# A paged-attention and LoRA kernel: one gather of 4 KB rows a step instead of four of 1 KB, unused matmuls at the start, and row numbers computed later

**Profile.** The page is one execution under the profiler, slowest core; times in us unless marked ns, Lnnn a source line. Parts: engine busy times, 40 slices in busy tenths (PEclk is TensorE's granted clock), DMA queues, the critical chain, the costliest instruction groups (busy, mean ns, idle before and its releaser), DMA issues.

```text
span 1190.3 us, 19890 instructions
## 1 busy us (share of the span) xinstructions
PE 1157.3 (97%) x6864; PEld 1015.2 (85%) x6864; DVE 931.2 (78%) x2294; ACT 758.3 (64%) x2017; POOL 886.9 (75%) x957
## 2 busy tenths in 40 slices
PE   7789999999999999999999999999999999999997
PEld 4568888888888888888888888888888888888886
DVE  6678778878778878787788787887787877887875
ACT  3356657756667666666677566676666756775763
POOL 6677778777787778877787777877778777877751
PEclk9799999999999999999999999999999999999999
DMA  5232112210122011121021101220112210011100
GB/s 198 84 115 82 36 32 76 66 42 23 32 89 66 25 37 40 68 71 36 28 80 49 59 20 36 89 63 27 37 30 77 72 36 26 29 36 54 37 28 27
DMA packets 19770, 64.20 MB, mean 54 GB/s; under 512 B 5203, under 2 KB 5459, under 8 KB 17622
## 3 DMA queue, kind: packets, MB, share of 16 engines
q0 software_dynamic: 12800, 34.10, 9.7%
q1 hardware_dynamic: 6726, 28.58, 6.6%
q10 hardware_dynamic: 144, 0.26, 0.1%
HBM read 60.82 MB, written 2.10 MB: 53 GB/s over the span
## 4 chain that ended last, share of the span: by engine, by line
PE 78%; POOL 13%; DVE 4%; issue 2%; DMA 1%; ACT 1%; POOLq 0%; SPq 0%; DVEq 0%; ACTq 0%
PE ps_s L406 10%; PE ps_r L260 10%; PE ps_r L261 10%; PE ps_r L262 10%; PE ps_o L260 6%; PE ps_o L261 6%; PE ps_o L262 6%; PE ps_s L261 5%; PE ps_s L262 5%; PE ps_s L260 5%; POOL prob L902 4%; POOL kv_raw L884 3%; PE ps_r L368 2%; PE ps_r L375 2%; POOL wqkv_lo L924 2%
## 5 line engine op out<-in xcount | busy, mean ns | idle before, releaser
L902 POOL TENSOR_SCALAR prob<-prob,inv_sum 128x640 f32<-128x640 f32 x256 | 247.9, 974 | 147.8 <-DVE inv_sum L791 147.8
L780 DVE CUSTOM_DVE_ANT_0 prob<-ps_s,mask 128x640 f32<-128x640 f32 x256 | 209.6, 819 | 172.9 <-PE ps_s L262 172.9
L884 POOL DMA_INDIRECT kv_raw<-kv,idx x256 | 259.3, 1013 | 85.4 <-issue 81.1
L562 ACT ACTIVATE prob<-prob,neg_max,rs 128x640 f32<-128x640 f32 x256 | 236.6, 924 | 104.1 <-DVE neg_max L786 93.1
L571 ACT ACTIVATE pT_hi<-ps_s 128x512 fp32r<-128x512 f32 x256 | 139.0, 597 | 138.5 <-PE ps_s L406 138.5
L260 PE MATMUL ps_r<-wqkv_hi,x1T_hi 128*128 128x512 f32 (+1 forms) x512 | 179.8, 351 | 0.0
L406 PEld LDWEIGHTS ps_s<-eye,prob 128*128 128x128 f32 x1280 | 147.4, 141 | 31.8 <-POOL prob L902 14.0
L406 PE MATMUL ps_s<-eye,prob 128*128 128x128 f32 x1280 | 164.7, 273 | 9.8 <-POOL prob L902 9.6
L262 PE MATMUL ps_r<-wqkv_hi,x1T_lo 128*128 128x512 f32 (+1 forms) x512 | 174.1, 340 | 0.0
L261 PE MATMUL ps_r<-wqkv_lo,x1T_hi 128*128 128x512 f32 (+1 forms) x512 | 173.2, 338 | 0.0
L666 DVE TENSOR_TENSOR pT_lo<-ps_s,pT_hi 128x512 fp32r<-128x512 f32 x256 | 164.2, 683 | 5.8 <-ACT pT_hi L571 1.7
(11 more groups left out here) (159 smaller groups left out, 2686.3 us busy)
## 6 DMA issues: line engine op xcount, KB each, us to landing
wqkv_raw<-wqkv SPq DMA_DIRECT2D x8, 1536.0 KB, 7.0
wo_raw<-wo SPq DMA_DIRECT2D x8, 1024.0 KB, 4.8
kv_raw<-kv,idx POOLq DMA_INDIRECT x256, 2.8
out<-acc SPq DMA_DIRECT2D x8, 256.0 KB, 2.1
wo_raw<-WT SPq DMA_DIRECT2D x4, 256.0 KB, 4.6
acc<-x SPq DMA_DIRECT2D x1, 1024.0 KB, 5.6
acc<-x SPq DMA_DIRECT2D x4, 256.0 KB, 3.9
acc<-xT SPq DMA_DIRECT2D x3, 256.0 KB, 5.1
```

Source lines behind the costliest of these rows:

```text
L562: nc.scalar.activation(prob[:, h], prob[:, h], ACT.Exp, scale=rs[:, b % 2, h:h + 1], bias=neg_max[:, h:h + 1], accum_out=row_sum[:, h:h + ...
L780: v.tensor_tensor_reduce(out=prob[:, h].rearrange("p (a n) -> p a n", a=2), in0=ps_s[:, 2 * (h % 2):2 * (h % 2) + 2, 0:NH], in1=mask[:, b] ...
L884: q.indirect_dma_start(out=kv_raw[:, b % 2, t], out_offset=None, in_=kv, in_offset=bass.IndirectOffsetOnAxis(ap=idx[:, n:n + 1], axis=0)). ...
L902: q.tensor_scalar(prob[:, h], prob[:, h], inv_sum[:, h:h + 1], 1.0, ALU.mult, ALU.mult).then_inc(prob_ready, 1)
```

**Starting point.**

- median of 3 runs: 1192.55 us (1182.31 to 1193.59)
- the profiled execution: time, span: 1192.08 us, 1190.3 us
- granted TensorE clock, mean: 0.994
- busy: PE, DVE, ACT, POOL: 97%, 78%, 64%, 75% of the span
- TensorE idle from 150 to 900 us: 5.6 us of 750
- first matmul; spacing of the 512-column matmuls from 8.3 to 10.9 us, and from 11.5 us: 7.74 us; 0.43 us; 0.23 us
- a VectorE operation on 128x8 or 128x32 elements at the start: 0.18 to 0.25 us
- VectorE: angles done; masks of batches 0 to 3; idle from 57.97 us: 23.4 us; 55.5 to 58.0 us; 3.37 us

**Task.**

```python
B, T, IN_F, R, SCALING = 8, 128, 512, 16, 2          # LoRA linear, residual
x = x + einsum('bti,oi->bto', x, W) + b + (x @ lora_As[adapter]) @ lora_Bs[adapter] * SCALING
D, HQ, HK, PAGES, PSIZE, NPP = 128, 32, 8, 64, 32, 16 # attention with a paged cache, residual
q, k, v = x @ Wq.T, x @ Wk.T, x @ Wv.T                # 32 query heads, 8 key/value heads
q, k = rope(rmsnorm(q, q_norm_w), pos), rope(rmsnorm(k, k_norm_w), pos)   # pos = seqlens[:, None] + arange(S)
kc = k_cache[block_table].reshape(bsz, 512, HK, D)    # 16 pages of 32 rows for each batch
vc = v_cache[block_table].reshape(bsz, 512, HK, D)
valid = arange(512)[None] < seqlens[:, None]          # the 128 new keys are always valid
scores = where(valid, q @ concat(kc, k).T / sqrt(D), -1e30)
x = x + (softmax(scores) @ concat(vc, v)).reshape(bsz, S, HQ * D) @ Wo.T
```

**Patch.** Cached keys are taken in quads. A gather names one quad number per partition, and one indirect DMA brings four consecutive cache rows (4 KB) to it; so a partition holds keys in another order, and the masks are made from key positions permuted likewise (in `wo_raw`, four copies, once). Which page a partition reads now depends on its place, and 12 small VectorE operations (`quad_pages`) compute it, placed behind the splits of the linear weights. The LoRA row numbers are released without waiting for the cache's. TensorE begins with 14 matmuls whose result nobody reads.

```diff
@@ constants and buffers @@
+QUADS = PSIZE // CT
+PGRP = P // PSIZE
+WARM = 14
-        idx_f = sb("idx_f", [P, B * CT])
-        idx = sb("idx", [P, B * CT], I32)
+        idx_f = sb("idx_f", [P, B])
+        idx = sb("idx", [P, B], I32)
...
+        key_pos = wo_raw[:, 0]
+        kv_quads = kv.rearrange("(r t) n -> r (t n)", t=CT)
@@ gathered @@
-            return (a - b) * (8 * CT) + (b // 2 + 1) * (16 * CT)
+            return (a - b) * 8 + (b // 2 + 1) * 16
@@ tensor, start @@
+            pe.wait_ge(ones_ready, 1)
+            for n in range(WARM):
+                pe.matmul(ps_o[:, 0:P], h_b[:, 0], h_b[:, 0], start=True, stop=True)
             for b in range(EARLY):
                 linear(b)
@@ vector @@
+            def quad_pages():
+
+                pages = table_f.rearrange("p (b t) -> p b t", t=CT)
+                v.tensor_tensor(table_diff[:], pages[:, :, 1:CT], pages[:, :, 0:CT - 1], ALU.subtract).then_inc(quad_step, 1)
+                for t in range(1, CT):
+                    v.tensor_scalar(quad_ge[:, t - 1:t], part_in_page, float(t * QUADS), None, ALU.is_ge).then_inc(quad_step, 1)
+                dve.wait_ge(quad_step, CT)
+                for t in range(1, CT):
+                    v.scalar_tensor_tensor(out=idx_f[:], in0=table_diff[:, :, t - 1], scalar=quad_ge[:, t - 1:t],
+                                           in1=pages[:, :, 0] if t == 1 else idx_f[:], op0=ALU.mult, op1=ALU.add).then_inc(quad_step, 1)
+                    v.scalar_tensor_tensor(out=quad[:], in0=quad_ge[:, t - 1:t], scalar=-float(QUADS),
+                                           in1=part_in_page if t == 1 else quad[:], op0=ALU.mult, op1=ALU.add).then_inc(quad_step, 1)
+                    dve.wait_ge(quad_step, CT + 2 * t)
+                v.tensor_scalar(idx_f[:], idx_f[:], float(QUADS), quad[:], ALU.mult, ALU.add).then_inc(quad_step, 1)
+                dve.wait_ge(quad_step, 3 * CT - 1)
+                v.tensor_copy(idx[:], idx_f[:]).then_inc(kv_idx_ready, 1)
...
-            then(v.tensor_scalar(b_idx[:], adapter_f, float(R), part, ALU.mult, ALU.add))
-            then(v.tensor_scalar(idx_f[:], table_f, float(PSIZE), part_in_page, ALU.mult, ALU.add))
-            v.tensor_copy(idx[:], idx_f[:]).then_inc(idx_ready, 1)
+            v.tensor_scalar(b_idx[:], adapter_f, float(R), part, ALU.mult, ALU.add).then_inc(idx_ready, 1)
...
             split_xT(1)
+            quad_pages()
@@ masks @@
-                dve.wait_ge(keys_in, 16)
+                if batches[0] == 0:
+                    dve.wait_ge(keys_in, 16)
+                    for t in range(CT):
+                        v.tensor_copy(key_pos[:, t * P:(t + 1) * P].rearrange("p (i t r) -> p i t r", i=PGRP, t=CT),
+                                      key_t.rearrange("p (t i r q) -> p i t r q", t=CT, i=PGRP, q=CT)[:, :, :, :, t]).then_inc(pos_permuted, 1)
+                    dve.wait_ge(pos_permuted, CT)
                 for b in batches:
-                    then(v.tensor_scalar(mask[:, b, 0:L], key_t, seq_f[:, b:b + 1], MASKED, ALU.is_ge, ALU.mult))
+                    then(v.tensor_scalar(mask[:, b, 0:L], key_pos, seq_f[:, b:b + 1], MASKED, ALU.is_ge, ALU.mult))
@@ gpsimd @@
             def gather(b):
 
-                for t in range(CT):
-                    n = b * CT + t
-                    q.indirect_dma_start(out=kv_raw[:, b % 2, t], out_offset=None, in_=kv,
-                                         in_offset=bass.IndirectOffsetOnAxis(ap=idx[:, n:n + 1], axis=0)).then_inc(kv_in[b % 2], 16)
+                q.indirect_dma_start(out=kv_raw[:, b % 2].rearrange("p t n -> p (t n)"), out_offset=None, in_=kv_quads,
+                                     in_offset=bass.IndirectOffsetOnAxis(ap=idx[:, b:b + 1], axis=0)).then_inc(kv_in[b % 2], 16)
...
+            pool.wait_ge(kv_idx_ready, 1)
             gather(0)
...
-                            q.tensor_scalar(idx_f[:], idx_f[:], float(PAGES * PSIZE), 1.0, ALU.add, ALU.mult).then_inc(idx_step, 1)
+                            q.tensor_scalar(idx_f[:], idx_f[:], float(PAGES * QUADS), 1.0, ALU.add, ALU.mult).then_inc(idx_step, 1)
```

More of the change, by code:

```diff
@@ L90, in cond_resid_kernel @@
         eye = sb("eye", [P, P])
-        idx_f = sb("idx_f", [P, B * CT])
-        idx = sb("idx", [P, B * CT], I32)
+        idx_f = sb("idx_f", [P, B])
+        idx = sb("idx", [P, B], I32)
+        table_diff = sb("table_diff", [P, B, CT - 1])
+        quad_ge = sb("quad_ge", [P, CT - 1])
+        quad = sb("quad", [P, 1])
         minus_half = sb("minus_half", [P, 1 + REP])
@@ L186, in cond_resid_kernel @@
         idx_ready = sem("idx_ready")
+        quad_step = sem("quad_step")
+        kv_idx_ready = sem("kv_idx_ready")
+        pos_permuted = sem("pos_permuted")
         ones_ready = sem("ones_ready")
```

**Effect.** The kernel now needs 1.2% less time.

The changed kernel takes 1176.20 us (median of 14 runs, 1166.89 to 1176.89), the kernel before in the same runs 1190.77 us (1181.53 to 1193.59). The ratio is 0.9882, with a 95% interval of 0.9862 to 0.9903: 1.2% faster. Nine of the 14 executions of before took 1190.5 to 1193.6 us and five 1181.5 to 1184.8 us; 13 of the changed kernel took 1174.9 to 1176.9 us at a mean granted clock of 0.994 to 0.996 and one 1166.89 us at 0.999, which is why the interval is as wide as it is.

What follows compares the result with a forecast made beforehand. The prediction took TensorE to bound the kernel in its steady part. Its terms, 9.5 + 2.6 + 0.4 - 0.5, made 12 us, from 1192.55 to about 1180.5 us, 8 times in 10 between 1172 and 1188.

Steps and rivals of the forecast that it cites:

- The long steps: Seven steps where GpSimd also splits the next qkv weights: three gathers fewer gain 7 to 11 us, likeliest 9.5.
- The first attention step: TensorE's wait there for the gathered cache falls by 1.6 us; a long GpSimd queue behind it gives perhaps 1 us.
- The start: Ahead of the first attention step: the qkv weights' transfer sets the stage's end, so earlier work there gains nothing.
- The unused matmuls: At the kernel's beginning: can raise the clock before 7.7 us, at most some 1.5 us on TensorE, but gain nothing.
- The earlier LoRA row numbers: In the start-up stage: LoRA row numbers come out two operations sooner, gaining 0.4 us.
- The costs: Row numbers (about 2.5 us on VectorE) and permuted key positions (about 1 us), mostly in idle time: 0.5 us lost.
- The ordinary steps: In 56 or so of 64 steps nobody waits for GpSimd's freed 3.7 us, so nearly all is worth nothing.

Runs made afterwards that it cites:

- start of the change alone: The kernel before, still with four gathers a step, plus only the 14 unused matmuls and the moved row numbers: 1191.46 us against 1191.49 us, ratio 1.0005.

**Why the time fell by 1.2%: gathers issued in seven of 64 steps.**

The prediction said 1180.5 us (1172 to 1188) and, at even odds, more than 1% faster; measured were 1176.2 us after 1190.8 us. It counted 12 us, and the traces show 16 us, the medians 14.6 us. Term by term:

**The long steps, put at 9.5 us: right in kind, a little small.** The main cause of the gain is GpSimd's time to issue gathers in the seven steps in which it also splits half of the next qkv weights. Before, GpSimd worked there without a pause from the split (3.67 us) through four gathers (one of 1.63 us and three of about 0.95 us, each behind a gap of 0.30 us) to the last normalised probabilities; the step took 18.7 us instead of 17.2 us, and TensorE waited for the probabilities, 8.5 us over the kernel. With one gather the step takes 17.16 us. In the traces the seven steps gained 10.75 us, a step being counted from one start of GpSimd's inverse root (`rs`) to the next. Putting three gathers back in these seven steps alone, into a buffer that nobody reads, took the changed kernel from 1176.2 to 1187.15 us, and the steps back to 18.85 us. Putting them back in 54 other steps, 162 gathers, left it at 1175.86 us. The prediction had held back 1.5 of 11 us, in case VectorE or ScalarE should hold these steps up with their own shares of the split. They do not: three gathers weigh 3.7 us, and all of the 1.6 us a step came through.

**The first attention step, put at 2.6 us: right.** From step 0 to step 1 the traces gained 2.33 us. TensorE had waited 1.62 us for the second cache gather, whose four issues stood behind one another in GpSimd's queue, and 0.97 us for the first probabilities (timeline of before); both waits are gone.

```profile
83.77 1.64 PE L406 MATMUL ps_s<-eye,prob 128*128 128x128 f32 x13 [0.97 <-POOL prob L902]
```

With three extra gathers issued ahead of that gather in the changed kernel TensorE waited 3.05 us, and the kernel took 1180.3 us. The wait is longer than the old one because one gather of 4 KB rows takes 4.4 us (median) from issue to landing, one of 1 KB rows 2.8 us. The Trainium skill (DMA: Bandwidth & Descriptors, Anatomy of one DMA) fits a gather's kind of DMA by about 2.0 us plus the bytes at 436 GB/s, an estimate of 2.3 us for 128 KB and 3.2 us for 512 KB; both measured times are longer, the large one by more, and they decide. The time lost, 4.1 us, is more than the wait; the granted clock read 0.50 from 72 to 75 us behind it, where the kernel before had 1.00 behind its wait, so a part of the loss is the clock.

**The start, put at nothing: this step failed.** The prediction held that the qkv weights' arrival sets the end of the stage, so that what comes ahead of it gives nothing. It looked at ScalarE's wait for the weights at 29.75 us and stopped there. TensorE's largest idle time between its first matmul and the first step ended later, before the transposes at 50.10 us (timeline of before), and these start at 48.46 us now, for 1.74 us gained by the `rs` of step 0.

```profile
50.10 1.11 PE L347 MATMUL ps_s<-eye,acc 128*128 128x128 f32 x4 [4.96 <-DVE acc L725]
```

The transposes wait for VectorE, which has to finish its two splits of the qkv weights first, and the end of those goes with GpSimd's progress, not with VectorE's own start or the weights' arrival:

| trace | VectorE's splits: start, end | GpSimd's `v_hi`: start | end of splits minus it |
|---|---|---|---|
| before | 39.52, 47.18 us | 44.98 us | 2.20 us |
| start of the change alone | 41.49, 47.18 us | 45.01 us | 2.17 us |
| changed kernel | 40.20, 45.54 us | 43.38 us | 2.16 us |
| extra gathers in the long steps | 39.88, 45.72 us | 43.55 us | 2.17 us |
| extra gathers in the other steps | 39.43, 45.68 us | 43.52 us | 2.16 us |
| no unused matmuls | 38.97, 45.73 us | 43.55 us | 2.18 us |
| extra gathers ahead of the tables | 39.38, 46.16 us | 43.97 us | 2.19 us |
| extra gathers ahead of the second gather | 39.36, 46.13 us | 43.95 us | 2.18 us |

VectorE's start varies by 2.5 us among these traces and has no bearing on the end; the end comes 2.16 to 2.20 us after GpSimd begins to split the cached values. What the program makes the splits wait for is not the reason: it is ScalarE's `hi` parts alone, and those were done at 33.94 us before and at 34.50 us in the changed kernel. Two splits that took 2.58 us in a later step (at 609.93 us before) take 5.3 to 7.7 us here, while GpSimd does its long elementwise work, as in the timeline of VectorE in the kernel before and, second, in the changed one:

```profile
39.52 7.66 DVE L666 TENSOR_TENSOR wqkv_lo<-wqkv_raw,wqkv_hi 128x768 fp32r<-128x768 f32 x2
47.11 1.74 DVE L666 TENSOR_TENSOR pT_lo<-prob,pT_hi 128x512 fp32r<-128x512 f32 x1
```

```profile
40.20 5.34 DVE L681 TENSOR_TENSOR wqkv_lo<-wqkv_raw,wqkv_hi 128x768 fp32r<-128x768 f32 x2
45.46 1.75 DVE L681 TENSOR_TENSOR pT_lo<-prob,pT_hi 128x512 fp32r<-128x512 f32 x1
```

The Trainium skill (SBUF — State Buffer, SBUF: two separate sides) says that VectorE and GpSimd share one pair of ports, that it is locked for a whole instruction, and that a VectorE operation with two inputs in SBUF and a GpSimd operation that reads SBUF contend for it. The splits read two SBUF tiles, and their stretching from 2.58 us to 5.34 and 7.66 us beside GpSimd's work agrees; no run took that work away to show that the ports are the reason. GpSimd's chain began earlier because three gathers less stood ahead of the rotary tables. Its timeline of before and of the changed kernel:

```profile
27.91 1.27 POOL L930 TENSOR_TENSOR cos_q<-prob,qk 128x512 f32<-128x512 f32 x1
...
44.98 1.40 POOL L895 TENSOR_SCALAR v_hi<-kv_raw 128x512 fp32r<-128x512 f32 x1
```

```profile
26.28 1.26 POOL L964 TENSOR_TENSOR cos_q<-prob,qk 128x512 f32<-128x512 f32 x1 [1.83 <-ACT prob L605]
...
43.38 1.35 POOL L929 TENSOR_SCALAR v_hi<-kv_raw 128x512 fp32r<-128x512 f32 x1
```

Both lead by 1.6 us, and the transposes by 1.64 us. It would be more had the tables not to wait 1.83 us for ScalarE's sines.

How much of this lead reaches the first step also depends on the clock. Behind TensorE's idle time the granted clock read 0.50 in all eight traces. In the kernel before it was back at 1.00 at 59 us, in the changed kernel at 57 us; in the four traces of the changed kernel with some edit where it was back at 54.6 to 56 us, the `rs` of step 0 came at 59.51 to 59.89 us instead of 60.56 us. That the gain comes with the gathers is shown: the unused matmuls and the moved row numbers alone, on the kernel before, left the transposes at 50.11 us and the time at a ratio of 1.0005. That it comes by this chain rests on the eight traces; the run that was to delay the tables by itself, with three extra gathers ahead of them, delayed them by only 0.6 us, moved the transposes by as much, to 49.08 us, and could not be told in the time (1176.33 us), as its clock was back 2 us earlier.

**The unused matmuls, put at nothing: right.** Without them the changed kernel took 1175.64 us, the same. The end of this stage hangs on GpSimd's queue, and they did not raise the rate either (last section).

**The earlier LoRA row numbers, put at 0.4 us: no gain shows.** With this part and the unused matmuls alone on the kernel before, the first gather started at 6.19 us instead of 6.70 us, but the load of the qkv weights was issued at 19.58 us, as before (19.59 us), and the transposes stayed at 50.11 us.

**The costs, put at 0.5 us: about that size, but not in idle time.** The 12 operations for the row numbers took VectorE from 9.63 to 11.5 us, under 2 us for an estimate of 2.5 us; the angles were done 1.5 us later (24.94 us). That is not free: ScalarE's sines wait for the angles, and the tables on GpSimd, which set the end of this stage, wait for the sines. ScalarE's second sine, in the kernel before and in the changed one:

```profile
24.71 0.61 ACT L590 ACTIVATE prob<-prob 128x512 f32<-128x512 f32 x1
```

```profile
25.51 0.61 ACT L605 ACTIVATE prob<-prob 128x512 f32<-128x512 f32 x1
```

It comes 0.80 us later, and the tables started behind it; so the head could have gained up to 0.8 us more, an estimate from these two rows. The angles alone don't explain it here, since ScalarE's load of its function table also ended 0.70 us later (24.87 us after 24.17 us), behind TensorE's LoRA products; in two other traces, without the unused matmuls and with the extra gathers ahead of the tables, ScalarE stood idle for the angles for 0.38 and 0.55 us. The copies of the key positions took 0.82 us where VectorE idled afterwards for 2.41 us.

**The ordinary steps, put at nothing: nearly right.** They gained 1.25 us in sum, 23 ns each on average. 162 extra gathers did not bring that back, so GpSimd's issue time isn't its cause; what is stays open.

**What to carry to other kernels.**

The busy share of a helping engine says little: GpSimd lost 189 us of work, and the span 16 us. Look for the few steps in which that engine has something extra to do, compare their length with the others', and price the change there and not by the average step. In a start-up stage, follow the waits up to the last idle time of the engine that bounds the kernel, not only to the first transfer that somebody waits for; and where VectorE and GpSimd both work on SBUF, look whether VectorE's end moves with GpSimd's queue, as it did here. Compare the granted clock of two traces before a difference of 1 us in a start-up stage is given a cause.

**What the hardware did unexpectedly.**

The moment at which TensorE's first 512-column matmuls go from a spacing of 0.43 us to one of 0.23 us varies among executions of the same start-up code: 10.4, 10.4, 10.8, 11.6, 12.9 and 12.9 us in six kernels with the 14 unused matmuls in front, which kept TensorE busy from 1.4 us on. Without them it came at 10.2 us in one kernel and at 11.2 us in another, where the first matmul started at 7.04 and 7.74 us. More than six microseconds of matmuls with 17 rows and 128 columns did not bring the higher rate forward here. The granted clock of the profile is 1.00 in all of this stretch, so the rate of these matmuls must be read from their spacing.

The stretch at a granted clock of 0.50 behind TensorE's idle time near 48 us also varies: it ended between 54.6 and 57 us in six traces of the changed kernel and its edits, four of them with transposes within 0.2 us of 48.5 us.

What an indirect gather of 128 rows costs GpSimd went here by the instruction ahead of it and not by the size of its rows. Directly behind another gather it took 0.94 to 0.96 us, and a gap of 0.30 us, in most cases, at 256 B, at 1 KB and (one gather in each trace of the changed kernel, at 0.96 us) at 4 KB a row. Behind the rotary operation it took 1.10 us and behind the split of the qkv weights 1.62 us, at 1 KB a row in the kernel before and at 4 KB in the changed one.
